# Retention layer and routed expert on 8 cores: the last tile reordered, the expert pass by tiles

**Profiler page.** How to read it: one execution, slowest core, us unless ns; L and a number is a source line. 1 busy time by engine, 2 the same in 40 slices (tenths; PEclk the granted TensorE clock), 3 DMA queues, 4 the chain that set the end, 5 groups by cost and what they waited for, 6 DMA issues and landing times.

```text
span 1130.0 us, 19330 instructions; the slowest of 8 cores (1123.6 to 1130.0 us)
## 1 busy us (share of the span) xinstructions
PE 1058.8 (94%) x5603; PEld 536.7 (47%) x5706; DVE 739.1 (65%) x1833; ACT 405.6 (36%) x730; POOL 159.4 (14%) x250
## 2 busy tenths in 40 slices
PE   2888898999999999999999999999999999998686
PEld 1344454444445544555444445544455544444542
DVE  3355566676777666666767677766666767665486
ACT  2354433333333333333333333333333333336392
POOL 3011101111111111101111111111110111111100
PEclk9999999999999999999999999999999999999697
DMA  9998534555554444444556464443444554439568
GB/s 210 166 178 141 94 93 85 103 103 104 103 87 100 92 88 76 93 99 90 104 103 104 103 92 98 92 93 69 102 86 100 96 103 104 66 74 330 174 273 323
DMA packets 176164, 135.36 MB, mean 120 GB/s; under 512 B 150334, under 2 KB 150462, under 8 KB 174016
## 3 DMA queue, kind: packets, MB, share of 16 engines
q1 hardware_dynamic: 173136, 116.68, 46.7%
q0 software_dynamic: 2496, 17.31, 9.5%
q10 hardware_dynamic: 432, 0.14, 0.1%
HBM read 82.98 MB, written 31.46 MB: 101 GB/s over the span
## 4 chain that ended last, share of the span: by engine, by line
PE 84%; DMA 8%; DVE 3%; issue 2%; ACT 1%; POOL 1%; DVEq 0%; SPq 0%; ACTq 0%; POOLq 0%
PE PA L459 52%; PE PA L474 19%; DMA w_sb<-wqkvg 7%; PE PO L545 2%; PE PO L531 2%; PE PO L534 2%; PE PS L688 2%; PE PT L484 1%; PE PS L518 1%; DMA x<-x 1%; PE PO L706 0%; ACT v_sb L1228 0%; PE PA L706 0%; POOL grs L378 0%; DMA wp_sb<-wd_d,mask 0%
## 5 line engine op out<-in xcount | busy, mean ns | idle before, releaser
L459 PE MATMUL PA<-w_sb,zT 128*128 128x512 bf16 x2897 | 687.2, 380 | 6.0 <-DVE x L822 1.9
L459 PEld LDWEIGHTS PA<-w_sb,zT 128*128 128x128 bf16 x2976 | 288.4, 98 | 294.4 <-issue 5.0
L474 PE MATMUL PA<-wp_sb,aog 128*128 128x512 bf16 x1002 | 225.7, 381 | 2.8 <-ACT aog L1094 1.8
L1109 ACT ACTIVATE v_sb<-PA,dneg 128x256 bf16<-128x256 f32 x124 | 58.7, 474 | 336.9 <-PE PA L459 336.9
L864 DVE TENSOR_TENSOR sT<-PS,mask 128x512 bf16<-128x512 f32 x64 | 44.3, 692 | 173.5 <-PE PS L518 173.5
L474 PEld LDWEIGHTS PA<-wp_sb,aog 128*128 128x128 bf16 x1024 | 100.4, 98 | 117.1 <-issue 3.9
L1116 ACT ACTIVATE gate<-PA 128x512 bf16<-128x512 f32 x124 | 74.0, 597 | 141.7 <-PE PA L459 141.6
L857 DVE SCALAR_TENSOR_TENSOR U<-U,dc,PO 128x256 bf16<-128x256 bf16 x240 | 99.4, 476 | 3.4 <-PE PO L545 3.3
L792 DVE BATCH_NORM_STATS2 gst<-aog 128x6 f32<-128x256 bf16 x120 | 51.0, 425 | 76.8 <-ACT aog L1127 76.8
L1127 ACT ACTIVATE aog<-PO 128x512 bf16<-128x512 f32 x120 | 71.1, 593 | 1.3 <-PE PO L534 1.3
L807 DVE TENSOR_SCALAR aog<-aog,gmv,grs 128x256 bf16<-128x256 bf16 x240 | 64.2, 343 | 1.9 <-POOL grs L378 1.9
(11 more groups left out here) (175 smaller groups left out, 917.9 us busy)
## 6 DMA issues: line engine op xcount, KB each, us to landing
x<-x SPq DMA_DIRECT2D x32, 512.0 KB, 5.4
xp<-x SPq DMA_DIRECT2D x28, 512.0 KB, 4.5
w_sb<-wqkvg POOLq DMA_DIRECT2D x12, 1024.0 KB, 39.7
w_sb<-xp SPq DMA_DIRECT2D x24, 512.0 KB, 17.8
out<-w_sb SPq DMA_DIRECT2D x24, 512.0 KB, 3.8
tabq<-tabs SPq DMA_DIRECT2D x30, 256.0 KB, 4.9
tabk<-tabs SPq DMA_DIRECT2D x30, 256.0 KB, 4.8
wp_sb<-wproj POOLq DMA_DIRECT2D x4, 1024.0 KB, 11.9
```

Of the source, the lines that this page charges most:

```text
L459: mm = E.matmul(PA[n % 3][:], zT_of(t)[:, k * 128:(k + 1) * 128], w_sb[:, nb, k, :], start=(k == 0), stop=(k == KF - 1))
L474: mm = E.matmul(PA[n % 3][:], ggT[:, vt * 128:(vt + 1) * 128], wp_sb[:, vt, h * 512:(h + 1) * 512], start=(vt == 0), stop=(vt == 15))
L1109: E.activation(v_of(t)[:, h * 256:(h + 1) * 256], PA[n % 3][:, 0:256], AF.Copy, scale=dneg[:, h:h + 1])
```

**Old kernel.**

- time, median of 3 runs: 1129.65 us (1128.1 to 1130.29)
- the profiled execution's own time: 1131.81 us
- its span on the slowest core: 1130.0 us (cores: 1123.6 to 1130.0)
- TensorE busy: 1058.8 us (94%)
- VectorE busy: 739.1 us (65%)
- ScalarE busy: 405.6 us (36%)
- GpSimd busy: 159.4 us (14%)
- chain that ended last: PE 84%, DMA 8%, DVE 3%, issue 2%
- bytes moved: 135.36 MB, mean 120 GB/s

**Reference program.**

```python
x = hidden_states                                  # (8, 4096, 1024)
z = layernorm(x)
q, k, v = split(z @ W_qkv); q, k = rotary(q), rotary(k)     # 8 heads, 128 / 128 / 256
out = causal_decayed_retention(q, k, v)
x = x + (silu(z @ W_g) * groupnorm(out)) @ W_proj
z2 = layernorm(layernorm(x))                       # folded into one scale and shift per row
z_sent = z2.mean(axis=1)                           # over all 4096 positions of a sequence
probs = softmax(batchnorm(z_sent) @ Wr + br)
idx, gate = argmax(probs), max(probs)              # one expert of 8 for a sequence
h = relu(z2 @ W_down[idx] + b_down[idx])           # 64 hidden channels
x = x + (h @ W_up[idx] + b_up[idx]) * gate
```

**Modification.** For tile 31 queries, keys and the gated outputs of tiles 30 and 31 are transposed on TensorE, outputs 31 stand between its gate blocks, and its gated outputs go to buffers of their own. The sync engine has no transposes left in its list for tile 31, so its x' loads stand right behind the last queries. The sums for the router are taken over 31 tiles, and tile 31 is added by matmuls on its x' itself. The exponent is off the way to the index. In the expert pass, ten buffers for norms (before 6), sixteen for transposed tiles (before three of four tiles each), hidden blocks of one or two tiles in two PSUM banks, and the norms of tiles 14 to 31 all on ScalarE.

```diff
-PZ, PQK, PG = 5, 4, (0, 1, 2, NT - 1)
+PZ, PQK, PG = 5, 4, (0, 1, 2, NT - 2, NT - 1)
...
-Z2_DVE = [5, 7, 9, 11] + [t for t in range(12, NT) if t % 2]
+Z2_DVE = [4, 5, 7, 9, 11, 13]
 Z2_ACT = [t for t in range(NT) if t not in Z2_DVE]
+HG = [(0,), (1,)] + [(t, t + 1) for t in range(2, NT, 2)]
+HG_OF = {t: g for g, tiles in enumerate(HG) for t in tiles}
...
# sync engine
+    def on_pe(t):
+        return t < PQK or t == NT - 1
...
             for i in range(3, NT):
-                if i >= PQK:
+                if not on_pe(i):
                     tr_q(i)
                 else:
                     E.wait_ge(S["qr"], i + 1)
...
# tensor engine
-            for p in range(4):
-                outputs(NT - 1, p)
-            block_proj(NT - 2, 0)
-            block_proj(NT - 2, 1)
-            for t in range(4):
-                ty(t)
-            tg(NT - 1, 0)
-            tg(NT - 1, 1)
-            block_proj(NT - 1, 0)
-            block_proj(NT - 1, 1)
-            for t in range(4, 6):
-                ty(t)
-
-            E.wait_ge(S["zacc"], NT)
+            i = NT - 1
+            for nb in range(4):
+                block_qkvg(i, nb)
+                outputs(i - 1, nb)
+            block_proj(i - 2, 0)
+            block_proj(i - 2, 1)
+            block_qkvg(i, 4)
+            state(i - 1, 0)
+            tq(i)
+            block_qkvg(i, 5)
+            state(i - 1, 1)
+            tk(i)
+            block_qkvg(i, 6)
+            state(i - 1, 2)
+            scores(i, 0)
+            block_qkvg(i, 7)
+            state(i - 1, 3)
+            scores(i, 1)
+            tg(i - 1, 0)
+            tg(i - 1, 1)
+            block_qkvg(i, 8)
+            outputs(i, 0)
+            outputs(i, 1)
+            block_qkvg(i, 9)
+            outputs(i, 2)
+            outputs(i, 3)
+            block_qkvg(i, 10)
+            block_qkvg(i, 11)
+            block_proj(i - 1, 0)
+            tg(i, 0)
+            block_proj(i - 1, 1)
+            tg(i, 1)
+            block_proj(i, 0)
+            block_proj(i, 1)
+
+            ty(0)
+            ty(1)
+
+            E.wait_ge(S["zacc"], NT - 1)
             E.wait_ge(S["ones"], 1)
             E.wait_ge(S["nsum"], 1)
             E.wait_ge(S["xadd"], 2 * NT)
             for k in range(KF):
                 E.matmul(PA[2][:, k:k + 1], zacc[:, k * 128:(k + 1) * 128], ones[:, 0:1],
                          start=True, stop=True)
-            E.matmul(PA[2][:, 8:9], ones, nsum, start=True, stop=True).then_inc(S["zs_mm"], 1)
-            ty(6)
+            E.matmul(PA[2][:, 8:9], ones, nsum, start=True, stop=True).then_inc(S["zs0_mm"], 1)
+            ty(2)
+            ty(3)
+            E.wait_ge(S["zs0"], 1)
+            E.wait_ge(S["a2r"], NT)
+            for k in range(KF):
+                E.matmul(PA[2][:, 40 + k:41 + k], xs2[NT - 1][:, k * 128:(k + 1) * 128], a_t[:, NT - 1:NT],
+                         start=True, stop=True)
+            E.wait_ge(S["a2"], NT)
+            E.matmul(PA[2][:, 48:49], ones, na_t[:, NT - 1:NT], start=True, stop=True).then_inc(S["zs_mm"], 1)
+            ty(4)
...
             def h_mm(g):
-                E.wait_ge(S["zt2"], 4 * g + 4)
...
-                for k in range(KF):
-                    mm = E.matmul(PS[0:64, :], wd_bf[:, k * 64:(k + 1) * 64], zt2[g % 3][:, k, :],
-                                  start=(k == 0), stop=(k == KF - 1))
+                for j, t in enumerate(HG[g]):
+                    E.wait_ge(S["zt2"], t + 1)
+                    for k in range(KF):
+                        mm = E.matmul(PH[g % 2][0:64, j * 128:(j + 1) * 128], wd_bf[:, k * 64:(k + 1) * 64],
+                                      zt2[t % NZT][:, k * 128:(k + 1) * 128], start=(k == 0), stop=(k == KF - 1))
...
             h_mm(0)
-            h_mm(1)
-            for t in range(NT):
-                if t % 4 == 0 and t > 0 and t // 4 + 1 < 8:
-                    h_mm(t // 4 + 1)
-                y_mm(t)
-                if t + 12 < NT:
-                    ty(t + 12)
+            for g, tiles in enumerate(HG):
+                if g + 1 < len(HG):
+                    h_mm(g + 1)
+                for t in tiles:
+                    y_mm(t)
+                    if t + 10 < NT:
+                        ty(t + 10)
...
# vector engine, behind the last gating
             E.wait_ge(S["sT"], 2 * NT)
             E.memset(ones, 1.0).then_inc(S["ones"], 1)
-            E.wait_ge(S["a2"], NT)
-            E.reduce_sum(nsum, na_t[:], AX.X).then_inc(S["nsum"], 1)
+            E.wait_ge(S["a2"], NT - 1)
+            E.reduce_sum(nsum, na_t[:, 0:NT - 1], AX.X).then_inc(S["nsum"], 1)
             norm2(7)
+            x_add(NT - 1, 0)
+            E.wait_ge(S["xadd"], 2 * NT - 1)
+            E.wait_ge(S["mv2"], NT - 1)
+            E.bn_stats(b2t[:, 0, :], x_sb[3][:, 0:512])
+            norm2(9)
+            x_add(NT - 1, 1)
...
-            norm2(15)
             for t in range(NT):
                 y_add(t, 0)
                 y_add(t, 1)
-                if t + 16 in Z2_DVE:
-                    norm2(t + 16)
...
# scalar engine, expert pass
-            for t in range(12, NT):
-                if t % 4 == 0 and t > 12:
-                    relu(t // 4 - 2)
-                if t + 4 in Z2_ACT:
-                    norm2(t + 4)
-                ev_y(t)
-            relu(6)
-            relu(7)
+            for t in range(10, NT):
+                ev_y(t)
+                if t == 10:
+                    relu(2)
+                elif t % 2:
+                    relu((t - 5) // 2)
+                if t + 4 < NT:
+                    norm2(t + 4)
+            for g in range(14, len(HG)):
+                relu(g)
```

More of the change, by code:

```diff
@@ L56, in t_order @@
              ("g0", 2), ("g1", 2)]
-    order += [("y", t) for t in range(4)]
-    order += [("g0", NT - 1), ("g1", NT - 1)]
-    order += [("y", t) for t in range(4, NT)]
+    order += [("q", NT - 1), ("k", NT - 1), ("g0", NT - 2), ("g1", NT - 2), ("g0", NT - 1), ("g1", NT - 1)]
+    order += [("y", t) for t in range(NT)]
     return order
@@ L183, in build_nc @@
            + [x_sb[t % 4][:] for t in range(28, 32)])
[L184 to L187, removed]
+    z2 = [z_sb[:], qn[:], kn[:], rt1[:], rt2[:], qr[:], ao1[:, 0:1024], ao1[:, 1024:2048], kr[0][:], kr[1][:]]
+    NZ2 = 10
+    zt2 = [r[:, j // 2, (j % 2) * 1024:(j % 2 + 1) * 1024] for r in (v_sb, gate, aog) for j in range(4)]
+    zt2 += [zT[0][:], zT[1][:], U[:, 0:1024], U[:, 1024:2048]]
+    NZT = 16
+    hT = [qT[0:66, j * 256:(j + 1) * 256] for j in range(4)]
+    ggT_last = [tabq[:], tabk[:]]
     wd_f = wp_sb[:, 8, :].bitcast(F32)
@@ L198, in build_nc @@
     PY = [PA[0], PA[1], PO[0], PO[1]]
+    PH = [PS, PA[2]]
     names = ["cst", "ld", "pows", "cset", "mask", "bnr", "cab",
@@ L205, in build_nc @@
              "a_ev", "zT0", "zT1", "qT", "kT", "zTe", "qTe", "kTe", "ggTe", "ggT0", "ggT1", "ao",
-             "z2a", "z2d", "zt2", "nsum", "zs_mm", "c8", "zb0", "zb", "lg_mm", "lg", "mx", "nmx",
+             "z2a", "z2d", "zt2", "nsum", "zs0_mm", "zs0", "zs_mm", "c8", "zb0", "zb", "lg_mm", "lg", "mx", "nmx",
              "ex", "sum", "gbc", "oh", "ohm", "imax", "idx", "wd_in", "wu_in", "wd_bf", "wu_bf",
@@ L229, in t_free @@
             return "ggTe", 2 * PG.index(t) + int(kind[1]) + 1
-        return {"z": ("zTe", t + 1), "q": ("qTe", t + 1), "k": ("kTe", t + 1), "y": ("zt2", t + 1)}[kind]
+        return {"z": ("zTe", t + 1), "q": ("qTe", pe_count(t)), "k": ("kTe", pe_count(t)), "y": ("zt2", t + 1)}[kind]
     def zT_done(t):
@@ L235, in zT_done, with pe_count @@
         return f"zT{t % 2}", 16 * len(range(PZ + (t - PZ) % 2, t + 1, 2))
+    def on_pe(t):
+        return t < PQK or t == NT - 1
+    def pe_count(t):
+        return t + 1 if t < PQK else PQK + 1
     def qT_done(t):
-        return ("qTe", t + 1) if t < PQK else ("qT", 16 * (t - PQK + 1))
+        return ("qTe", pe_count(t)) if on_pe(t) else ("qT", 16 * (t - PQK + 1))
     def kT_done(t):
-        return ("kTe", t + 1) if t < PQK else ("kT", 16 * (t - PQK + 1))
+        return ("kTe", pe_count(t)) if on_pe(t) else ("kT", 16 * (t - PQK + 1))
     def ggT_done(t):
@@ L318, in _ @@
                     E.dma_start(out=tabq[:], in_=d_tabs[i + 1, :, 0]).then_inc(S["tabq_in"], 16)
-                if i >= PQK:
+                if not on_pe(i):
                     tr_k(i)
-                else:
+                elif i + 1 < NT:
                     E.wait_ge(S["kr"], i + 1)
@@ L464, in block_proj @@
                 n = A_SEQ[(f"p{h}", t)]
-                if h == 0:
+                last = t == NT - 1
+                if h == 0 and not last:
                     for sem, val in ggT_done(t):
@@ L473, in block_proj @@
                 for vt in range(16):
-                    mm = E.matmul(PA[n % 3][:], ggT[:, vt * 128:(vt + 1) * 128],
-                                  wp_sb[:, vt, h * 512:(h + 1) * 512], start=(vt == 0), stop=(vt == 15))
+                    if last and h == 0 and vt % 8 == 0:
```

(150 more changed lines are left out.)

**After the run.** The edit hardly moved the run time (+0.41%).

The kernel became slower: 1135.63 us, median of 7 runs, against 1130.29 us, median of 7 runs of the kernel before. The ratio is 1.0041, with a 95% interval of 1.003 to 1.0051. The medians and highest values of some runs contain disturbed executions; the ratios here use undisturbed ones alone. The profiled execution has a span of 1134.9 us (cores: 1127.6 to 1134.9).

What follows compares the result with a forecast made beforehand. TensorE is dense up to the last tile, then a chain of small steps sets the end. The pass starts about 15 us earlier, near 1060.5; ScalarE and stores give some back, ending near 1122 us, range 1114 to 1129.

Steps and rivals of the forecast that it cites:

- The pace on ScalarE: Expert pass: ScalarE's eviction (0.95 us), norm (1.13 us when packed) and half a relu make about 2.3 us a tile, against 1.6.
- Product 22 can't start before about 1104, the last store lands near 1122: End of pass: product t tied to the eviction of tile t+8; last ten tiles at the stores' pace, 1.5 us each.
- The pass starts about 15 us earlier: Start of the expert pass: earlier projections, shorter chain and no wait behind hidden blocks together bring it near 1060.5.
- The projections end 6 to 7 us earlier.: Last projections: tile 31's follows tile 30's almost at once, at about 6.9 us; new transposes cost some 2 us.
- The big sums before the last tile, and its own share straight from x', shorten the chain by about 3 us.: Router, after the last projection: sums taken before the last tile, that tile's share from x', about 3 us off.
- The shorter route to the index about 1, no wait behind two hidden blocks 5.: Router to first expert product: index about 1 us sooner; product needs only bias rows, not two four-tile blocks, 5 us.
- The rival named in the forecast: Expert pass: TensorE, less densely fed, stays at the low clock, some 3 us a tile, ending near 1135; slower 0.08.
- The earlier fetch of x': x' loads: said to help little by themselves and just keep the norms fed; no size given.

**Why the prediction was wrong.**

Forecast: 1122 us (1114 to 1129), faster with a chance of 0.84. Measured: 1135.63 us, slower by 0.41%. The sign was wrong: the gain ahead of the expert pass was sized at nearly twice its value, and the loss in the pass at about half.

**Main cause of the slower time: the norms of tiles 14 to 31 all on ScalarE.** With the odd ones put back on VectorE, and nothing else undone, the changed kernel took 1124.65 us, faster than the kernel before by 0.32%; its pass, from the first product to the end, fell from 66.4 to 57.8 us. The other way round, the kernel before with only these norms moved took 1140.42 us, 1.04% more, and its pass grew from 53.4 to 63.6 us. ScalarE was busy for 10.00 of every 10 us from 1080 to 1110 us, VectorE for 5.2 to 6.0. In the kernel before, ScalarE had already been busy for 10.00 of every 10 us from 1080 to 1100, and VectorE for 9.7: the moved norms only lengthened the list of an engine that had no time left. A norm took 1.25 us on ScalarE and 0.8 us on VectorE, and VectorE had the time free. The Trainium skill ("Trainium Architecture — The Big Picture", the table of the five engines) says that simple arithmetic is not what ScalarE is for and that VectorE is up to about three times as fast per element. The trace agrees in direction, with 1.5 times here.

**The pace on ScalarE was forecast rightly.** An eviction, a norm and half a relu were to take 2.3 us a tile; the trace shows 4.52 us for two. That this would still leave a gain was the mistake. The Trainium skill ("ScalarE: Activation LUTs", What ACT_TABLE_LOAD costs) gives 186 ns plus 0.833 ns per element, 93 ns more for each operand that is a pointer, and 93 ns of overlap in a row. By that page a norm of 1024 elements with two such operands is estimated at 1.22 us, and the trace has 1.23 to 1.25.

**"Product 22 can't start before about 1104, the last store lands near 1122": the pass was mis-sized.** The forecast amounts to 61.5 us of pass, 7 more than the slowest core's 54.4 before; measured were 66.4 by the median of the cores, 13.0 more. On the slowest core product 22 came 47.7 us after the first (1068.24 to 1115.97), not 43.5. ScalarE's first eviction of the loop began 2.0 us behind the first product, at 1070.20 us; its first four tiles took 10.45 us, 2.6 each, while a hidden block on TensorE took 1.92 us; and at the end the product stood behind one more transpose, a relu and a hidden block, 1.7 us after the eviction that it was tied to. (By the listing that is the eviction of tile 29; the forecast had put it one tile later.) From product 22 to the end were 18.9 us, where I had 18. The mechanism, products tied to evictions, held: with the transposes ahead by 6 tiles instead of 10, at equal work, the pass took 60.8 us instead of 66.4. The rest of the loss was not isolated: 2.8 us beyond the 10.2 that the norms cost in the old pass, or 4.4 us that stay with the odd norms back on VectorE (57.8 against 53.4). The rows offer two candidates: relus of two tiles (0.56 us each) in place of relus of four (0.77 us), and the state at the first product, when ScalarE had ten tiles evicted instead of twelve. Two tiles at 1.7 us, the pace with the norms shared (3.39 us for two), are an estimated 3.4 us more of its work inside the pass.

**"The pass starts about 15 us earlier": it started 7.4 us earlier by the median core.** Counted from the first output of tile 30 the first product came 7.8 us earlier, and 9.5 and 9.6 us in two more executions with the same code up to there (the one with the shorter lead of transposes, the one with the norms shared). Three terms:

- "The projections end 6 to 7 us earlier." Measured from the first output of tile 30, 2.6 us by the median core and 3.5 us on the core I had read. I had priced tile 31 as dense; TensorE waited 1.79 us for VectorE's masked scores and 1.06 us for its gating.
- "The big sums before the last tile, and its own share straight from x', shorten the chain by about 3 us." They were not before it: the listing kept the wait for all additions ahead of these sums, and I read past it. They began at 1043.35 us, released by the last projection's addition, and the chain then held them, two transposes and the last tile's sums one behind the other until 1051.73, 8.4 us, the last tile's sums wholly at the granted clock of 0.50 (3.52 us). The kernel before had one set of sums there, 4.0 us (1049.25 to 1053.23). The stretch from the projection to the logits had a median of 11.6 us instead of 11.1, and of 9.8 and 9.9 in the two more executions. What the sums would be worth really ahead stays open. With the wait removed and the sums moved up the ratio was 1.0041, as before, and the stretch 10.4 us; but that edit also put two transposes in front of the logits, which then started 1.9 us behind their input on every core. And where TensorE idled for about 1.5 us ahead of the last tile's sums, their 16 matmuls took 3.54 us on three of the cores, at a granted clock of 0.50 (1.2 GHz), and 1.92 us on two, at 0.99 and 1.00. The Trainium skill ("TensorE: Matmul & The Clock Gate", What's actually happening) says that the clock is set by how busy the array has been. Here cores of both kinds had idled alike, for 1.45 to 1.47 us, and no row shows why some fell earlier than others.
- "The shorter route to the index about 1, no wait behind two hidden blocks 5." Measured 5.7 us together. This step was right.

**The rival named in the forecast was not what happened.** I had feared TensorE at the low clock through the pass, ending near 1135 us. That the time agrees is chance, the cause is another: the granted clock from 1070 to 1110 us was 0.83 to 0.95, and TensorE waited for ScalarE (1.00 us ahead of every second transpose). A pair of tiles took 4.52 us whether its hidden block took 1.08 us (at 1084.39) or, at the low clock, 1.91 (at 1088.92). With the norms shared, the clock was 1.00 from 1070 to 1110 us and the small hidden blocks no hindrance.

The earlier fetch of x' was not run by itself; what it is worth alone stays open.

**What to carry to other kernels.**

Before moving work from one engine to another, write the per-tile sum of both engines for the new loop, and compare the larger with what limits the loop now: here 2.26 us of ScalarE (4.52 for two tiles) against the old pass's 1.63 (6.54 us from one relu of four tiles to the next, 1082.26 to 1088.80). Then multiply the difference by the tiles that are still to come: the forecast had 2.3 against 1.6, and over the 20 tiles that the old pass evicted behind its first product that is an estimated 14 us, near the 13.0 measured and twice the 7 it allowed. When one engine sets the pace, look also at how many items the order ties behind its last one, since all of them are added to the end. And when a listing says that work is taken ahead of the last item, read the waits in front of it.

**What the runs showed of the hardware.**

The recorded length of an instruction on a saturated ScalarE is not its price. In the changed kernel's pass the same eviction is recorded with 1.02 us at 1080.65 and 1.08 us at 1109.80, the norm with 1.25 and 1.32 us, while the distance between one pair of tiles and the next stays at 4.52 us (1080.65, 1085.17, 1089.69). After an idle spell the relu, which had grown from 0.55 to 0.65 us, was back at 0.56. Neighbours overlap in the record, so the distance from start to start is what a sum should use.

One execution held both clocks for the same work: in the kernel with the sums moved up, the 16 one-column fp32 matmuls of tile 31's sum took 3.54 us on one core (granted clock 0.50, 1.2 GHz) and 1.92 us on another (1.00 while they ran), behind idle times of 1.46 and 1.45 us.
